# Unrolling the image loop of a ViT tower's attention, with a shorter root and the next image's tokens finished elsewhere

### What is the reference?

```python
# tokens: patches of 16 samples, stride 8, rfft over the patch, one matmul
patches = xp[:, :, idx, :]                                  # idx: 16 neighbours, stride 8
x_emb = concat([rfft(patches).real, rfft(patches).imag]) @ W.T     # 4 images x 1024 tokens x 64
h = x_emb
# first attention, on layernorm(h): 16 query heads of 64, one key and value head, window 128
q, k, v = x @ wq.T, x @ wk.T, x @ wv.T
q = rmsnorm(rope(q), q_norm_w);  k = rmsnorm(rope(k), k_norm_w)
mask = (cols <= rows) & (rows - cols <= 128)
attn = softmax(where(mask, q @ k.T / 8, -1e30))
h = h + (attn @ v) @ wo.T
# then layernorm + top-2 experts, full attention with batchnorm, top-1 routed experts with capacity
```

### What was edited?

The loop over the images is written out, four times the body. The next image's tokens are left out in the last image; elsewhere two of their eight products move between the steps, three behind the second sums, and the last three, the turns and the copies go into the first chunks of local attention, the copies on VectorE in place of ScalarE. The last two pairs' blocks are reordered, so that the last plain block comes two blocks before the end, and the second sums use PSUM banks 2 and 3 and start behind the second to last block. The keys' norm matmul is split over two steps. The root takes eight operations in place of eleven, none of them a TENSOR_SCALAR; the two additions of a constant to the sums and the layernorm's scaled mean are rewritten in the same way.

```diff
         def layernorm(v, ch, src, dst, diff, work, stat, tiles):
             ch.step(v.tensor_reduce(stat[:, 0, :tiles], src, X, ALU.add))
-            ch.step(v.tensor_scalar(stat[:, 1, :tiles], stat[:, 0, :tiles], 1.0 / D, None, ALU.mult))
-            ch.step(v.tensor_tensor(diff, src, bc(stat[:, 1, :tiles], D), ALU.subtract))
+            ch.step(v.scalar_tensor_tensor(out=diff, in0=bc(stat[:, 0, :tiles], D), scalar=-1.0 / D, in1=src,
+                                           op0=ALU.mult, op1=ALU.add))
...
         def one_over_root(v, ch, dst, x):
-            half, y, t = (newton[:, k, 0:n] for k in range(3))
-            ch.step(v.tensor_scalar(half.bitcast(I32), x.bitcast(I32), 1, None, ALU.logical_shift_right))
-            ch.step(v.tensor_scalar(y.bitcast(I32), half.bitcast(I32), -1.0, float(0x5F3759DF), ALU.mult, ALU.add))
-            for k in range(3):
-                ch.step(v.tensor_tensor(t, y, y, ALU.mult))
-                ch.step(v.scalar_tensor_tensor(out=t, in0=t, scalar=-0.5, in1=x, op0=ALU.mult, op1=ALU.mult))
-                ch.step(v.scalar_tensor_tensor(out=dst if k == 2 else y, in0=t, scalar=1.5, in1=y, op0=ALU.add,
-                                               op1=ALU.mult))
+            y, t = (newton[:, k, 0:n] for k in range(2))
+            third = float(np.sqrt(0.375))
+            ch.step(v.scalar_tensor_tensor(out=y.bitcast(I32), in0=x.bitcast(I32), scalar=-0.5,
+                                           in1=first_guess[:, 0:1].to_broadcast([P, n]), op0=ALU.mult, op1=ALU.add))
+            ch.step(v.tensor_tensor(t, y, y, ALU.mult))
+            ch.step(v.scalar_tensor_tensor(out=t, in0=t, scalar=-0.5, in1=x, op0=ALU.mult, op1=ALU.mult))
+            ch.step(v.scalar_tensor_tensor(out=y, in0=t, scalar=1.5, in1=y, op0=ALU.add, op1=ALU.mult))
+            ch.step(v.tensor_tensor(t, y, y, ALU.mult))
+            ch.step(v.scalar_tensor_tensor(out=t, in0=t, scalar=third, in1=x, op0=ALU.mult, op1=ALU.mult))
+            ch.step(v.scalar_tensor_tensor(out=t, in0=t, scalar=1.25 / third, in1=t, op0=ALU.subtract, op1=ALU.mult))
+            ch.step(v.scalar_tensor_tensor(out=dst, in0=t, scalar=1.875, in1=y, op0=ALU.add, op1=ALU.mult))
...
-        K_SUMS, K_VALUES, K_NORMS, K_SCALED = 3, 4, 8, 9
-        Q_SUMS = (12, 20)
-        SUM_BANKS = (6, 0)
-        EARLY_STEPS = 3
+        K_SUMS, K_VALUES, K_NORMS, K_SCALED = 3, 4, (8, 9), 10
+        Q_SUMS = 12
+        SUM_BANKS = ((7, 6), (2, 3))
+        TOKEN_STEPS = (14, 16)
+        LATE_TOKENS = 3
+        STEPS = [(u, c) for u in range(len(PAIR_ORDER)) for c in range(2)]
+        STEPS[-3], STEPS[-2] = STEPS[-2], STEPS[-3]
+        LAST_FIRST = (len(PAIR_ORDER) - 1, 0)
+        def product_of(u, c):
+            return k_turned if (u, c) == LAST_FIRST else prod[:, u % 2, c, :]
...
         # project, TensorE (w: one of the two halves)
+                def k_norms(w):
                     pe.wait_ge(S["v_act"], 1)
                     pe.wait_ge(S["k_root"], 1)
-                    for w in range(2):
-                        ins = nc.tensor.matmul(bank[6 + w][:], ones[:], diag[:, w * HALF:(w + 1) * HALF], start=True,
-                                               stop=True)
-                    ins.then_inc(S["v_psum"], 1)
+                    nc.tensor.matmul(bank[6 + w][:], ones[:], diag[:, w * HALF:(w + 1) * HALF], start=True,
+                                     stop=True).then_inc(S["v_psum"], 1)
...
-                    if s == UNITS - 1:
-                        pe.wait_ge(S["q_root"], 2)
-                        pe.wait_ge(S["back0"], 16)
-                        for r in range(EARLY_STEPS):
-                            token_products(r, 7)
-                for r in range(EARLY_STEPS, STRIDE):
-                    ins = token_products(r, 7)
-                ins.then_inc(S["tok_done"], 1)
-                pe.wait_ge(S["xn_ready"], 1)
-                turn_halves(tokensT, 6, S["wo_done"])
+                    if s in TOKEN_STEPS and b + 1 < IMAGES:
+                        if s == TOKEN_STEPS[0]:
+                            pe.wait_ge(S["q_root"], 1)
+                            pe.wait_ge(S["back0"], 16)
+                        token_products(TOKEN_STEPS.index(s), 7)
+                q_sums(1)
+                if b + 1 < IMAGES:
+                    for r in range(len(TOKEN_STEPS), len(TOKEN_STEPS) + LATE_TOKENS):
+                        token_products(r, 7)
...
         # project, ScalarE
-                a.wait_ge(S["tok_done"], 1)
-                a.wait_ge(S["v_psum"], 3)
-                nc.scalar.activation(tokensT, bank[7][:], ACT.Copy).then_inc(S["xn_ready"], 1)
-                a.wait_ge(S["wo_done"], 1)
-                a.wait_ge(S["h_ready"], 1)
-                keep_tokens(6)
...
         # project, VectorE, q_sums
-                        ch.step(v.tensor_scalar(rq[:, w * CHUNKS // 2:(w + 1) * CHUNKS // 2, :, hh],
-                                                sums_turned.rearrange("p (c e) -> p c e", e=32)[:, :, 0:2], D * RMS_EPS,
-                                                None, ALU.add))
+                        ch.step(v.tensor_tensor(rq[:, w * CHUNKS // 2:(w + 1) * CHUNKS // 2, :, hh],
+                                                sums_turned.rearrange("p (c e) -> p c e", e=32)[:, :, 0:2],
+                                                rows(rms_eps[:].to_broadcast([P, 2]), CHUNKS // 2), ALU.add))
...
         # windowed, TensorE: chunk n
+                    if n == 1 and b + 1 < IMAGES:
+                        for r in range(len(TOKEN_STEPS) + LATE_TOKENS, STRIDE):
+                            ins = token_products(r, 7)
+                        ins.then_inc(S["tok_done"], 1)
+                    if n == 2 and b + 1 < IMAGES:
+                        pe.wait_ge(S["tokens_kept"], 1)
+                        turn_halves(tokensT, 6, S["tokens_turned"])
...
         # windowed, VectorE: chunk n
+                    if n == 2 and b + 1 < IMAGES:
+                        v.wait_ge(S["tok_done"], 1)
+                        v.tensor_copy(tokensT, bank[7][:]).then_inc(S["tokens_kept"], 1)
+                    if n == 3 and b + 1 < IMAGES:
+                        v.wait_ge(S["tokens_turned"], 1)
+                        v.tensor_copy(h_next.rearrange("p (w j) d -> p j w d", w=2),
+                                      bank[6][:].rearrange("p (j w d) -> p j w d", w=2, d=D)).then_inc(S["h_ready"], 1)
...
-        with nc.Fori(0, IMAGES) as b:
+        for b in range(IMAGES):
             stage(lambda block: project(block, b))
             stage(lambda block: windowed(block, b))
```

More of the change, by code:

```diff
@@ L127, in program @@
         moe_b2 = sb("moe_b2", [P, E * D], BF16)
+        first_guess, rms_eps = sb("first_guess", [P, 1]), sb("rms_eps", [P, 1])
         ones, ones_mean, zeros = sb("ones", [P, P]), sb("ones_mean", [P, P]), sb("zeros", [P, P])
@@ L199, in program @@
             "v_dve", "kprod", "scores_done", "bias_ready", "exp_done", "scaled", "transposed",
-            "pT_ready", "pTr_ready", "pv_done", "oT_ready", "wo_done", "sums_inverted",
+            "pT_ready", "pTr_ready", "tokens_kept", "tokens_turned", "pv_done", "oT_ready", "wo_done", "sums_inverted",
             "zero_done", "slots_ready", "pool_chain", "sent", *(f"back{k}" for k in range(CHUNKS_X)), "turned_back", "hid_act",
@@ L324, in _ @@
                 ch = Chain(v, S["dve_chain"])
+                v.memset(first_guess[:], float(0x5F3759DF))
+                v.memset(rms_eps[:], D * RMS_EPS)
                 v.memset(ones[:], 1.0)
@@ L432, in program @@
         UNITS = 2 * len(PAIR_ORDER)
-        K_SUMS, K_VALUES, K_NORMS, K_SCALED = 3, 4, 8, 9
-        Q_SUMS = (12, 20)
-        SUM_BANKS = (6, 0)
-        EARLY_STEPS = 3
+        K_SUMS, K_VALUES, K_NORMS, K_SCALED = 3, 4, (8, 9), 10
[5 more added lines that the diff above has]
+        STEPS[-3], STEPS[-2] = STEPS[-2], STEPS[-3]
+        STEP_OF = {step: s for s, step in enumerate(STEPS)}
         ROPE = (sbuf["rope_cos"], sbuf["rope_sin"])
+        LAST_FIRST = (len(PAIR_ORDER) - 1, 0)
+        def product_of(u, c):
+            return k_turned if (u, c) == LAST_FIRST else prod[:, u % 2, c, :]
         def project(block, b):
@@ L456, in token_values @@
                     ins.then_inc(S["v_psum"], 1)
-                def k_norms():
+                def k_norms(w):
                     pe.wait_ge(S["v_act"], 1)
                     pe.wait_ge(S["k_root"], 1)
-                    for w in range(2):
-                        ins = nc.tensor.matmul(bank[6 + w][:], ones[:], diag[:, w * HALF:(w + 1) * HALF], start=True,
-                                               stop=True)
-                    ins.then_inc(S["v_psum"], 1)
+                    nc.tensor.matmul(bank[6 + w][:], ones[:], diag[:, w * HALF:(w + 1) * HALF], start=True,
+                                     stop=True).then_inc(S["v_psum"], 1)
                 def q_sums(hh):
@@ L471, in q_sums @@
                     else:
```

(87 more changed lines are left out.)

### Where does the old version spend its time?

The page is one execution under the profiler, slowest core; times in us unless marked ns, Lnnn a source line. Parts: engine busy times, 40 slices in busy tenths (PEclk is TensorE's granted clock), DMA queues, the critical chain, the costliest instruction groups (busy, mean ns, idle before and its releaser), DMA issues. The chain is left out here.

```text
span 996.9 us, 21354 instructions
## 1 busy us (share of the span) xinstructions
PE 755.8 (76%) x8244; PEld 484.7 (49%) x8244; DVE 637.8 (64%) x1277; ACT 448.5 (45%) x1398; POOL 382.7 (38%) x432
## 2 busy tenths in 40 slices
PE   5578799777999587996869999996899964501870
PEld 5232677333775325773327764673577741301550
DVE  0477688485886666884768885677477747600780
ACT  0012899124995227991229972421666630200200
POOL 0035466154663353661436651471100000074475
PEclk9989999899999899998899999997999996755965
DMA  8144000080000440000710000005100021014300
GB/s 289 47 170 81 2 3 2 3 240 11 3 2 2 171 82 2 2 2 3 226 24 2 2 2 1 1 3 87 21 2 2 2 76 42 1 48 92 58 20 13
DMA packets 60142, 45.89 MB, mean 46 GB/s; under 512 B 51761, under 2 KB 57357, under 8 KB 59125
## 3 DMA queue, kind: packets, MB, share of 16 engines
q1 hardware_dynamic: 57590, 37.22, 14.6%
q10 hardware_dynamic: 144, 4.19, 1.1%
q0 software_dynamic: 2304, 3.04, 0.9%
HBM read 29.64 MB, written 7.15 MB: 37 GB/s over the span
## 5 line engine op out<-in xcount | busy, mean ns | idle before, releaser
L743 ACT ACTIVATE work<-ps,small,rq 128x160 f32<-128x160 f32 x512 | 242.9, 486 | 14.9 <-DVE small L694 14.8
L722 POOL TENSOR_TENSOR work<-work,small 128x512 f32<-128x512 f32 x128 | 133.1, 1040 | 148.5 <-DVE small L708 148.5
L691 DVE TENSOR_REDUCE ps<-ps 128x4 f32<-128x640 f32 x128 | 106.6, 833 | 59.2 <-PE ps L631 58.8
L265 PE MATMUL ps<-xT,s_proj_w 64*128 64x512 f32 x288 | 83.9, 704 | 47.5 <-DVE prod L573 26.7
L702 DVE COPY pT<-ps 128x640 f32<-128x640 f32 x128 | 105.5, 824 | 7.9 <-PE ps L644 7.9
L743 ACT ACTIVATION_READ_ACCUMULATOR work<-ps,small,rq 128x1 f32 x512 | 104.6, 204 | 0.0
L631 PE MATMUL ps<-kT,big 64*128 64x160 f32 x1024 | 100.9, 318 | 0.0
L1413 POOL DMA_INDIRECT sent_rows<-big,xb x32 | 30.9, 965 | 180.1 <-DVEq L1365 170.7
L601 POOL TENSOR_TENSOR big<-prod 128x1024 f32<-128x1024 f32 x32 | 75.3, 2359 | 50.5 <-DVE prod L573 50.3
L661 PE MATMUL ps<-pT,vwin 128*64 128x128 f32 x1024 | 84.2, 282 | 10.2 <-ACT big L731 2.4
L631 PEld LDWEIGHTS ps<-kT,big 64*128 64x128 f32 x1024 | 78.8, 197 | 0.1
(11 more groups left out here) (265 smaller groups left out, 1362.6 us busy)
## 6 DMA issues: line engine op xcount, KB each, us to landing
xb<-in_x SPq DMA_DIRECT2D x4, 4096.0 KB, 12.3
xb<-in_x ACTq DMA_DIRECT2D x1, 4096.0 KB, 15.1
vrem<-hl SPq DMA_DIRECT2D x64, 64.0 KB, 2.1
sent_rows<-empty_row SPq DMA_DIRECT2D x8, 325.0 KB, 9.4
s_proj_w<-in_proj_w SPq DMA_DIRECT2D x1, 1536.0 KB, 6.3
big<-sent_rows SPq DMA_DIRECT2D x5, 264.0 KB, 5.2
big<-sent_rows SPq DMA_DIRECT2D x5, 256.0 KB, 4.6
xb<-in_ffn_w SPq DMA_DIRECT2D x1, 1028.0 KB, 4.8
```

The lines of the kernel that those rows point to most:

```text
L265: ins = nc.tensor.matmul(bank[banks + w][:], proj_w[half_rows(w), cols], xT[half_rows(w), :], start=True, stop=True)
L691: ch.step(v.tensor_reduce(row_max(c), ps[:, s_banks(c), 0:2 * SPAN].rearrange("p e (h k) -> p e h k", h=2), X, ALU.max))
L722: g.tensor_tensor(probs[:, c % 3, :, 0:P], probs[:, c % 3, :, 0:P], bc(small[:, c % 4, 3, :], P), ALU.mult)
L743: nc.scalar.activation(probs[:, c % 3, q, :], bank[2 * (c % 2) + e][:, SPAN * hh:SPAN * hh + SPAN], ACT.Exp, bias=small[:, c % 4, 1, q:q + ...
```

### How long did it take before?

| | |
|---|---|
| median of three runs | 1003.0 us |
| profiled execution | 998.69 us |
| its span | 996.9 us |
| granted TensorE clock, mean | 0.898 of full speed |
| busy PE / DVE / ACT / POOL | 755.8 / 637.8 / 448.5 / 382.7 us |

### What happened to the run time?

Change in run time: -3.3%.

The changed kernel takes 969.67 us (median of four runs, 967.91 to 973.74) against 1005.91 us for the kernel before beside it (999.85 to 1015.01): a ratio of 0.9665, 95% interval 0.9599 to 0.9731, so 3.35% faster. The profiled execution took 969.34 us, its span is 967.1 us against 996.9. The profiled execution before, 998.69 us, lies at the fast end of its runs, so the two traces show 29.8 us of a difference of about 36 between the medians.

What follows compares the result with a forecast made beforehand. One engine holds up the rest at three places per image: 20 us (end of projection), 12 (seams), 13 (keys' root, projection), plus 3 (later layers), less local attention's cost, make about 45 off 998.7: 954 us, range 938 to 970.

Steps and rivals of the forecast that it cites:

- The seams: Between images: TensorE idle 5.72 us for the loop's jump against 1.65 at a plain barrier; three save about 4 us each, 12 us.
- The rival: Fourfold code: if 5.72 us is instruction fetching, eight stage heads could each pay 4 us, about 1005 us; no separate chance given.
- The end of projection: Last product to first score, 10.6 us: second sums run under the last product, saving 5.0 us an image, 20 us for four.
- the assumed 5.6 us from first transpose to first score: End of projection after the change: first transpose to last root operation, less three operations of about 0.32, plus the barrier.
- The keys' root: In VectorE's unbroken series: its first TENSOR_SCALAR, 1.49 us, read as a GpSimd wait the new forms lack; 1.3 us an image.
- Projection, which holds the keys' root: Keys' root wait, three operations fewer, first query sums and keys' norm together: 3.3 us an image, 13 us.
- the three operations fewer: In the keys' root: three operations less, 0.2 us each, per image.
- The 0.4 us at the first query sums: In projection: about 0.4 us an image saved at the first query sums.
- the 1 us where the keys' norm held up a projection: In projection: about 1 us an image saved where the keys' norm held up a projection.
- The head of local attention: First chunks: tokens' products, turns and copies cost perhaps 1 us in three images, as TensorE and VectorE wait for ScalarE's exponentials.
- The later layers: Layers after the images: shorter roots give about 3 us.

### Why the direction was right and the size was not

The forecast was 954 us, from a sum of 45 us taken off; the traces show 29.8 us off, and the median was 969.67 us. The gain comes from three places, each with its number: the stretch from the last product to the first score (43.2 to 29.5 us over four images), the seams between the images (14.7 to 3.1 us) and projection (144.4 to 134.2 us). What was lost comes from one: local attention grew from 309.6 to 317.4 us. The forecast had 15.2 us more off than the traces show: 6.3 of them in the stretch from the last product to the first score, 4.8 in local attention, 2.8 in projection, 2.0 in the later layers and 0.3 at the seams, less 0.9 that came at places it did not count.

- **The seams were forecast at 12 us and gave 11.7.** The idle TensorE between two images was put down to the loop's jump. With nothing but the loop written out, each seam fell from about 4.9 to 1.0 us. The rival, that a longer program makes every stage's head pay, would have kept seams near 5 us; they fell to 1.0.
- **The end of projection was forecast at 20 us and gave 13.75.** The step was right in kind: the second sums run under the last product, the copies are gone, and the root has three operations less. What failed is the assumed 5.6 us from first transpose to first score; it is 7.4. The two additions, taken at 0.18 us each, take 0.40 and 1.41, since the shorter chain brought them under GpSimd's last two additions, 1.45 us an image. With GpSimd's last addition cut to a thirty-second, the second took 0.19 us and the stretch fell to 6.16 us. The barrier took 1.26 us in place of 1.0, most of the rest.
- **The keys' root was forecast to lose a wait of 1.3 us an image by its new form; it did not.** This step was wrong. I read the wait as one of TENSOR_SCALAR. The new form's first operation had a median of 1482 ns in place of 1507. What the operations that waited share is that all their inputs lie in SBUF: with the additions' constant read from PSUM, both additions ran at 0.19 us beside GpSimd, and the next operation, with both inputs in SBUF, waited instead, 1.48 us in place of 0.29. The trace before the change shows the same for the old form. In the third image, under one GpSimd addition that ran from 337.66 to 340.01 us, a TENSOR_SCALAR that reads PSUM took 0.17 us, and the keys' root, a TENSOR_SCALAR that reads SBUF, started just after that and took 1.49 us, to 340.03:

```profile
338.23 0.17 DVE L577 TENSOR_SCALAR rk<-ps 128x8 f32<-128x8 f32 x1 [0.65 <-PE ps L446]
```

The Trainium skill, "SBUF — State Buffer", section "SBUF: two separate sides", says that VectorE and GpSimd share a port pair, which a VectorE operation needs in a mode with two ports or, against a GpSimd operation that reads SBUF, with two inputs in SBUF, and that whichever starts first holds it for its whole instruction while the other is blocked. The trace of the changed kernel agrees: the root's first operation, with two inputs in SBUF, took 1.12 us in the second image and ended at 194.27, GpSimd's addition at 194.25. Whether the old form, with one input tensor, ran in such a mode no trace shows.

- **Projection, which holds the keys' root, was forecast at 13 us as a whole and gave 10.2, in part by luck.** Of the parts of that forecast only the three operations fewer came, at 0.2 us each. The 0.4 us at the first query sums did not: in the second image the first addition there took 0.58 us before and 0.61 after, beside a GpSimd addition both times. Nor did the 1 us where the keys' norm held up a projection: VectorE's one wait of 1.30 us there became two, of 0.44 and 0.89 us. What the timelines show in their place, over four images, is 2.3 us less of VectorE's operations other than the products, 2.8 us less between the first projection matmul and the first product, and 5.1 us less idle time of VectorE between its operations. The last two go with the granted clock: behind a seam the first two microseconds of projection were at 0.50 in all three images before and at 1.00, 0.71 and 1.00 after, and in the changed kernel VectorE sat idle for 3.2 to 3.5 us in the images with a mean clock of 0.95 or above and for 5.2 in the one at 0.90. At a mean clock of about 0.95 the stage took 34.5 us before and 32.9 after, at 0.90 it took 35.9 and 35.5; but three of the four images ran at 0.95 or above after, and one before. That the change brought this about is not shown: with the loop alone written out the seams were as short, and the first product still came after 2.2, 1.2 and 1.9 us, where it was 2.2 each time before and 1.2, 1.4 and 1.2 in the changed kernel.
- **The head of local attention was forecast to cost 3 us and cost 7.8.** The forecast priced the tokens' work in the first chunks and overlooked what its removal does ahead of them: TensorE, before the change idle for 1.65 us ahead of the scores, is now idle for 3.90 us (6.62 in the last image). The granted clock is 0.50 in the first three microseconds, eight score matmuls take 1.30 us in place of 0.72, and three token products 3.98 in place of 2.8. With idle products on TensorE in that gap and the token work left in the chunks, local attention took 76.98 us in the three images that have it, against 79.5 to 79.8 without them and 77.4 before the change. So the loss went with the clock alone, the placing unchanged. In the last image, which has no token work in its chunks, the slow start cost 0.9 us (78.3 against 77.4); the other 1.2 to 1.5 us of the first three images came where token work met the slow clock. The last image kept a slow start, or a slow stretch a little later, in every variant of the changed kernel, and its 0.9 us were not won back.
- **The later layers were forecast at 3 us and gave about 1.** Even that is not the roots': with the loop written out and the old roots kept, what follows the images took 390.85 us, as in the changed kernel (390.87, against 391.83 before), and in its variants 392.3 to 393.0. No gain of the shorter roots is shown there.

The sum then reads: 11.7 + 13.75 + 10.2 off, 7.8 on, and about 1.9 for the start, the output weights and what follows the images: 29.8 us.

### What carries over to other kernels?

When a chain on one engine is made shorter, look at what the other engines then do at the same moment: here VectorE's additions came under a GpSimd operation (1.45 us an image), and TensorE, relieved of work, came to its next stage at half clock (2.5 to 2.8 us an image). Work that fills a gap of TensorE ahead of a stage may be worth more there than hidden inside it. Before a wait is put down to the form of an operation, compare it with another form beside the same neighbour, and note which inputs lie in SBUF. Where a stage's time moves with the clock, compare images at like clock before a gain is put down to the change.

### What did the runs show of the hardware?

The loop's jump cost about 3.9 us at each seam beyond the plain barrier of 1.0 us. A VectorE addition with one input in PSUM ran at 0.19 us beside a GpSimd addition that held one with two SBUF inputs for up to 1.41; eight elements of a TENSOR_SCALAR took 0.17 us from PSUM and 1.49 from SBUF beside another. And the same code for projection took 32.9 us in one image and 35.5 to 36.9 in another of the same execution, at mean granted clocks of 0.95 to 1.00 and of 0.86 to 0.90, which is as much as some steps of this change.
